# Two places of a two-block transformer with two Fourier mixing blocks: where the products with x stand, and two sums moved into matmuls

**Profile.** How to read it: one execution, slowest core, us unless ns; L and a number is a source line. 1 busy time by engine, 2 the same in 40 slices (tenths; PEclk the granted TensorE clock), 3 DMA queues, 4 the chain that set the end, 5 groups by cost and what they waited for, 6 DMA issues and landing times.

```text
span 114.5 us, 2814 instructions; the slowest of 8 cores (113.3 to 114.5 us)
## 1 busy us (share of the span) xinstructions
PE 103.2 (90%) x1078; PEld 84.1 (73%) x1078; DVE 56.9 (50%) x167; ACT 68.0 (59%) x170; POOL 39.8 (35%) x77
## 2 busy tenths in 40 slices
PE   6989997999999899998799988999989999998770
PEld 4767885886877677896587767796857789986660
DVE  5766686885611380026354879761118401147472
ACT  3759589796895453457476269979646341055810
POOL 7784999600147275003079990000003000000000
PEclk9999999999999999999999999999999999999999
DMA  3812567639999992000035674000000000000002
GB/s 90 164 48 75 151 189 205 212 100 159 377 364 301 288 314 113 9 0 0 0 106 178 194 221 104 0 0 0 6 0 0 0 6 0 0 3 0 6 0 69
DMA packets 6643, 11.59 MB, mean 101 GB/s; under 512 B 1462, under 2 KB 4990, under 8 KB 6502
## 3 DMA queue, kind: packets, MB, share of 16 engines
q1 hardware_dynamic: 5264, 8.76, 25.4%
q0 software_dynamic: 1280, 2.53, 7.7%
q10 hardware_dynamic: 86, 0.12, 0.5%
HBM read 6.65 MB, written 0.20 MB: 60 GB/s over the span
## 4 chain that ended last, share of the span: by engine, by line
PE 79%; DVE 10%; ACT 6%; issue 3%; DVEq 0%; ACTq 0%
PE bank L1077 9%; PE bank L1010 8%; PE bank L1085 7%; PE bank L1027 6%; PE bank L983 5%; PE bank L944 5%; PE bank L1093 4%; DVE neg_max L517 4%; PE bank L980 3%; PE bank L955 3%; PE bank L1098 3%; PE bank L924 3%; PE bank L1066 3%; PE bank L1041 2%; PE bank L1216 2%
## 5 line engine op out<-in xcount | busy, mean ns | idle before, releaser
L517 DVE TENSOR_REDUCE neg_max<-bank 98x2 f32<-98x392 f32 (+1 forms) x36 | 20.4, 603 | 6.1 <-PE bank L983 4.5
L742 ACT ACTIVATE PT<-bank 98x392 f32<-98x392 f32 (+1 forms) x30 | 14.5, 511 | 3.3 <-PE bank L1010 2.5
L388 POOL TENSOR_TENSOR rstd<-veps,half_pow 128x1 f32<-128x1 f32 x8 | 4.4, 555 | 29.9 <-DVE veps L472 29.8
L1010 PE MATMUL bank<-q_aug,k_aug 127*98 127x196 f32 (+1 forms) x96 | 14.5, 270 | 0.0
L1010 PEld LDWEIGHTS bank<-q_aug,k_aug 127*98 127x98 f32 (+1 forms) x96 | 11.7, 178 | 0.8 <-ACT PT L742 0.6
L1077 PE MATMUL bank<-yT,w_up 128*128 128x256 f32 (+1 forms) x48 | 10.9, 381 | 0.5 <-DVE yT L533 0.5
L983 PE MATMUL bank<-k_aug,q_aug 127*98 127x196 f32 x48 | 9.0, 286 | 1.8 <-DVE neg_max L517 1.3
L1077 PEld LDWEIGHTS bank<-yT,w_up 128*128 128x128 f32 (+1 forms) x48 | 8.9, 189 | 2.2 <-DVE yT L533 1.0
L983 PEld LDWEIGHTS bank<-k_aug,q_aug 127*98 127x98 f32 x48 | 5.8, 163 | 4.4 <-DVE neg_max L517 3.2
L770 ACT ACTIVATE hidden<-bank 128x256 f32<-128x256 f32 x12 | 4.6, 384 | 7.3 <-PE bank L1077 7.3
L291 POOL DMA_DIRECT2D q_aug<-st x12 | 6.6, 555 | 5.3 <-DVE st L499 5.3
(11 more groups left out here) (124 smaller groups left out, 199.9 us busy)
## 6 DMA issues: line engine op xcount, KB each, us to landing
w_up<-in_w_up SPq DMA_DIRECT2D x2, 768.0 KB, 9.3
w_down<-in_w_down SPq DMA_DIRECT2D x2, 576.0 KB, 10.8
w_mix<-in_w_mix SPq DMA_DIRECT2D x1, 1032.0 KB, 16.5
k_aug<-st POOLq DMA_DIRECT2D x16, 64.0 KB, 2.3
q_aug<-st SPq DMA_DIRECT2D x12, 64.0 KB, 2.5
q_aug<-st POOLq DMA_DIRECT2D x12, 64.0 KB, 2.2
q_aug<-st_r SPq DMA_DIRECT2D x12, 56.0 KB
q_aug<-st_r POOLq DMA_DIRECT2D x12, 56.0 KB, 2.4
```

The lines of the kernel that those rows point to most:

```text
L517: v.tensor_reduce(dst, src.rearrange("p (r m) -> p r m", r=2), AX.X, ALU.max, negate=True).then_inc(S["max"], 1)
L742: s.activation(PT[0:rows, p % PT_SLOTS, 0:m], bank[P2_BANK[p % 3]][0:rows, 0:m], ACT.Exp).then_inc(S["exp"], 1)
L1010: last = t_.matmul(b[0:keys, at:at + m], of(k_aug, j)[0:ROWS, e, c + keys * k:c + keys * k + keys], of(q_aug, j)[0:ROWS, e, c:c + m], star ...
```

**Timings so far.**

| what | value |
|---|---|
| time before, median of 2 runs | 116.63 us (116.56 to 116.7) |
| profiled execution, its own time | 116.3 us |
| its span on the slowest core | 114.5 us (cores 113.3 to 114.5) |
| TensorE matmuls busy | 103.2 us, 90% |
| VectorE / ScalarE / GpSimd busy | 56.9 / 68.0 / 39.8 us |
| granted TensorE clock | 0.999 to 1.0 on every core |
| chain that ended last | PE 79%, DVE 10%, ACT 6%, issue 3% |

**Computes.**

```python
# attention block, twice
out = softmax(q @ k + rel) @ v            # per head, in windows
x = x + (out @ proj_w + proj_b)
x = x + mlp(layernorm(x))

# Fourier block, twice (L2 with norm='ortho', L3 without)
xf = rfft2(x)
o1 = relu(complex_mix(xf, w1) + b1)       # block diagonal, 8 blocks of 24
o2 = softshrink(complex_mix(o1, w2) + b2, 0.01)
x = irfft2(o2) + x
```

**Modification.**

1. End of each attention block: the x product of the second token tile moves from ahead of the `o_nat` transposes to behind the first tile's projection of heads 0 to 7. The second tile's projection of those heads moves behind the last `o_tok` transposes.
2. Fourier, half p = 1 (groups 2 and 3): VectorE writes the shrunk modes straight into `xf_next` and no longer adds `xf`. TensorE instead mixes `xf` by products of their own, which accumulate into the same banks.
3. Inverse transform, first of three pieces of modes: VectorE no longer forms `RATIO * o2 + shrunk`. It makes `o2_times = RATIO * o2` ahead of time, and TensorE transforms `o2_times` and `shrunk` by products of their own into the same banks.

```diff
@@ -202,6 +202,7 @@
         both = sb("both", [128, 4, PAIRED])
         shrunk = sb("shrunk", [128, 3, C])
         o2_sum = sb("o2_sum", [128, 3, C])
+        o2_times = sb("o2_times", [FC[0], C])
         o1 = sb("o1", [128, 4, FC[0] + SLOT])
         over = sb("over", [128, 3, C])
         o2 = sb("o2", [128, 3, C])
@@ -215,7 +216,7 @@
                    z_mm=3, inv_sum=3, o_tok=3, oT_mm=3, oT=3, proj=2, x1=2, x2=2, x2_mm=4, x2_dve=2, x2_act=2,
                    up=MC, gelu=MC, down=2,
                    fwd_done=4, xf_dve=2, xf_act=2, mix1_done=4, relu_act=2, relu_dve=2, relu_next=4, first_done=1, rest_done=1,
-                   mix2_pair=2, over_pair=2, added=2, changed=2, both=2, paired=2, alone=2, shrunk=3,
+                   mix2_pair=2, over_pair=2, added=2, changed=2, both=2, paired=2, alone=2, times=1, shrunk=3,
                    first_over=1, rest_over=1, first_ready=2, rest_ready=1, inv_done=2, f_out=2)
         S = {k: sem(k) for k in PER}
         preset = sem("preset")
@@ -614,6 +615,10 @@
 
                 z = bank[SHRINK_BANK[p]][:, 0:2 * FREQ].rearrange("p (g e) -> p g e", g=2)
                 need(dve, "over_pair", 0, p + 1)
+                if p:
+                    v.scalar_tensor_tensor(out=xf_next[:, 2:4, :], in0=z, scalar=LAMBDA, in1=over_pair[:, 2:4, :],
+                                           op0=ALU.add, op1=ALU.min).then_inc(S["changed"], 1)
+                    return
                 v.scalar_tensor_tensor(out=added[:, 2 * p:2 * p + 2, :], in0=z, scalar=LAMBDA, in1=over_pair[:, 2 * p:2 * p + 2, :],
                                        op0=ALU.add, op1=ALU.min).then_inc(S["added"], 1)
                 need(dve, "xf_act", 0, p + 1)
@@ -649,16 +654,22 @@
                 if f == 0:
                     v.scalar_tensor_tensor(out=o2[0:rows, at, :], in0=src, scalar=LAMBDA, in1=over[0:rows, at, :],
                                            op0=ALU.add, op1=ALU.min).then_inc(ready, 1)
+                elif k == 0:
+                    v.scalar_tensor_tensor(out=shrunk[0:rows, at, :], in0=src, scalar=LAMBDA, in1=over[0:rows, at, :],
+                                           op0=ALU.add, op1=ALU.min).then_inc(ready, 1)
                 else:
                     v.scalar_tensor_tensor(out=shrunk[0:rows, at, :], in0=src, scalar=LAMBDA, in1=over[0:rows, at, :],
                                            op0=ALU.add, op1=ALU.min).then_inc(S["shrunk"], 1)
-                    need(dve, "shrunk", 0, k + 1)
+                    need(dve, "shrunk", 0, k)
                     v.scalar_tensor_tensor(out=o2_sum[0:rows, at, :], in0=o2[0:rows, at, :], scalar=RATIO, in1=shrunk[0:rows, at, :],
                                            op0=ALU.mult, op1=ALU.add).then_inc(ready, 1)
 
             for f in range(2):
                 for k in range(3):
                     shrink(f, k)
+                if f == 0:
+                    need(dve, "first_ready", 0, 1)
+                    v.tensor_scalar(o2_times[:, :], o2[0:FC[0], 1, :], RATIO, None, ALU.mult).then_inc(S["times"], 1)
             for t in range(TILES):
                 need(dve, "inv_done", 0, t + 1)
                 v.scalar_tensor_tensor(out=y_out[:, t, :].rearrange("p (g e) -> p g e", g=4), in0=bank[2 + t][:, 0:C].rearrange("p (g e) -> p g e", g=4),
@@ -1041,13 +1052,12 @@
                     last = t_.transpose(bank[7][0:64, TOK + 128 * t:TOK + 128 * t + 128], o_tok[:, j, t, :], ident[:, :])
                 last.then_inc(S["oT_mm"], 1)
 
-            def residual_before_proj(l):
+            def residual_before_proj(l, t):
                 if l:
-                    need(pe, "x2", l - 1, 2)
+                    need(pe, "x2", l - 1, t + 1)
                 else:
                     pe.wait_ge(ld_x, 16)
-                for t in range(TILES):
-                    t_.matmul(bank[OUT_BANK[t]][:, 0:C], ident[:, :], x[:, t, :], start=True, stop=False)
+                t_.matmul(bank[OUT_BANK[t]][:, 0:C], ident[:, :], x[:, t, :], start=True, stop=False)
 
             def rows_before_down(l):
                 pe.wait_ge(ld_rows, 16)
@@ -1058,11 +1068,11 @@
                 need(pe, "x1", l, t + 1)
                 t_.matmul(bank[DOWN_BANK[t]][:, 0:C], ident[:, :], x[:, t, :], start=False, stop=False)
 
-            def project_out(l, part):
+            def project_out(l, part, tiles):
                 need(pe, "oT", l, part + 2)
                 pe.wait_ge(ld_proj[l], 16)
                 rows = (KD, KR + 1)[part]
-                for t in range(TILES):
+                for t in tiles:
                     last = t_.matmul(bank[OUT_BANK[t]][:, 0:C], oT[0:rows, part, 128 * t:128 * t + 128], w_proj[l][0:rows, part, :],
                                      start=False, stop=(part == 1))
                     if part == 1:
@@ -1156,12 +1166,14 @@
                         if cut(U) and 3 <= U and t == 1:
                             transpose_o(l, quad(U) - 1)
                         if U == UNITS + 1 and t == 0:
-                            residual_before_proj(l)
+                            residual_before_proj(l, 0)
                         if U == UNITS + 1 and t == 2:
-                            project_out(l, 0)
+                            project_out(l, 0, (0,))
+                            residual_before_proj(l, 1)
                         if U == UNITS + 2 and t == 0:
                             transpose_out(l, QUADS - 1)
-                            project_out(l, 1)
+                            project_out(l, 0, (1,))
+                            project_out(l, 1, (0, 1))
                         if i < 2 and t < P1_TILES[i]:
                             if l or P1_TILES[0] * i + t >= EARLY:
                                 value_step(l, P1_TILES[0] * i + t)
@@ -1205,9 +1217,9 @@
                 return t_.matmul(bank[SHRINK_BANK[g // 2]][:, at:at + FREQ], w_mix[:, 0, W2 + 128 * g:W2 + 128 * g + 128], o1[:, g, 0:FREQ],
                                  start=True, stop=True)
 
-            def back(rows, at, t):
-                return t_.matmul(bank[2 + t][:, 0:C], inv[0:rows, at, 128 * t:128 * t + 128], o2_sum[0:rows, at, :],
-                                 start=(at == 1), stop=(at == 0))
+            def back(rows, at, t, modes):
+                return t_.matmul(bank[2 + t][:, 0:C], inv[0:rows, at, 128 * t:128 * t + 128], modes,
+                                 start=(modes is times), stop=(at == 0))
 
             for t in range(TILES):
                 pe.wait_ge(out_ready, t + 1)
@@ -1234,11 +1246,23 @@
             for g in range(4):
                 last = other_modes(0, g)
             last.then_inc(S["rest_done"], 1)
-            for g in range(4):
+            def mix_transform(g):
+
+                need(pe, ("xf_dve", "xf_act")[g % 2], 0, 2)
+                t_.matmul(bank[MIX1_BANK[1][g]][:, 0:FREQ], w_mix[:, 1, 128 * g:128 * g + 128], xf[:, g, :], start=True, stop=False)
+
+            def mix_next(g):
                 need(pe, "paired", 0, g // 2 + 1)
                 need(pe, "alone", 0, g // 2 + 1)
-                t_.matmul(bank[MIX1_BANK[1][g]][:, 0:FREQ], w_mix[:, 1, 128 * g:128 * g + 128], xf_next[:, g, :], start=True, stop=True)\
+                t_.matmul(bank[MIX1_BANK[1][g]][:, 0:FREQ], w_mix[:, 1, 128 * g:128 * g + 128], xf_next[:, g, :], start=(g < 2), stop=True)\
                     .then_inc(S["mix1_done"], 1)
+
+            mix_transform(2)
+            mix_next(0)
+            mix_next(1)
+            mix_transform(3)
+            mix_next(2)
+            mix_next(3)
             need(pe, "first_ready", 1, 0)
             for g in range(4):
                 need(pe, "relu_next", 0, g + 1)
@@ -1248,13 +1272,17 @@
             for g in range(4):
                 last = other_modes(1, g)
             last.then_inc(S["rest_done"], 1)
+            times = o2_times[:, :]
+            need(pe, "times", 0, 1)
+            for t in range(TILES):
+                back(FC[0], 1, t, times)
             for z in range(2):
                 need(pe, "first_ready", 1, z + 1)
                 for t in range(TILES):
-                    back(FC[0], 1 + z, t)
+                    back(FC[0], 1 + z, t, (shrunk, o2_sum)[z][0:FC[0], 1 + z, :])
             need(pe, "rest_ready", 1, 1)
             for t in range(TILES):
-                back(2 * SLOT, 0, t).then_inc(S["inv_done"], 1)
+                back(2 * SLOT, 0, t, o2_sum[:, 0, :]).then_inc(S["inv_done"], 1)
```

**After the run.** Change in run time: -0.63%.

The changed kernel took 115.69 us (median of 12 runs), and the kernel before, on the same chips, 116.45 us (median of 11). The ratio is 0.9937, with a 95% interval of 0.9916 to 0.9958: about 0.7 us less. Of the forecast sum of 1.76 us less than half arrived. In some executions one or more cores show a lower granted clock and take some per cent longer (125.12 us at 0.86 for one of the 12), and the ratios and intervals here, unlike the medians, leave these out.

A forecast was written before the change was run, and what follows sets the result against it. Latency was taken as the bound: short operations handed between TensorE, ScalarE and VectorE, TensorE partly free. The terms 0.9 + 0.56 + 0.3 = 1.76 us gave 114.9 us, forecast as 115.0 us for tight fits and queueing, range 114.4 to 115.9.

The forecast's parts named there:

- forecast sum: Ends of both attention blocks 0.9 us, addition of xf 0.56 us, inverse transform 0.3 us: 1.76 us less in all.
- this one term: Ends of both attention blocks: the o_nat transposes start about 0.45 us earlier in each, counted twice, 0.9 us.
- With one tile ahead, those products end near 36.65, and the transposes start about 0.45 us earlier.: Attention block's end: one x product fewer ahead of the o_nat transposes, division and second transposes move too, 0.45 us each block.
- VectorE's addition of `xf` replaced by two products of TensorE: Second half of xf_next: the addition leaves the chain, extra mixing products run while TensorE waits, 0.56 us.
- The sum for the inverse transform's first piece left to TensorE: Inverse transform: VectorE delivers the last piece 0.38 us sooner, TensorE then limits that piece, about 0.3 us stays.
- The way to the other side: TensorE's order: added products delay chain work, moved ones delay o_tok transposes, about 117.2 us; no chance of its own.

**Why the prediction was right in the Fourier stage and wrong at the ends of the attention blocks.**

**The main cause of the measured outcome.** The kernel became 0.7 us faster, and the whole gain comes from the Fourier stage, where TensorE's idle time took over two additions of VectorE. The stages there are 0.84 us shorter on every core: 0.57 us between the first `xf` copy and the second block's `over` (7.70 to 7.13), and 0.27 us from there to the output (3.35 to 3.08). A kernel with only the two Fourier parts (116.09 us beside 116.42) has the same two stages, 7.13 and 3.08 us. The moved x products brought nothing: with them alone the kernel took 116.4 us beside 116.42, and the stretch from the last `o_nat` copy to the GELU table load stayed at 2.81 us in both blocks. The time, 115.69 us, lies inside the forecast range of 114.4 to 115.9, but 0.7 us above the point forecast of 115.0. That is nearly all this one term, which made up 0.9 of the 1.76 us of the forecast sum and came to nothing. The kernel before came out at 116.45 us, 0.18 us under the 116.63 us that the forecast started from, which hid a little of it. The range took in the loss by its width, while the prediction had not seen the wait that caused it. So it was luck, as far as the attention blocks go, that the time fell inside.

**The step that failed: "With one tile ahead, those products end near 36.65, and the transposes start about 0.45 us earlier."** It took the end of TensorE's x products as the only thing still holding the `o_nat` transposes after the `o_nat` copy, as those ended just when the transposes' matmul began (37.14 both). But the function that issues the transposes has a second wait, for ScalarE's copy of the previous quad out of the same PSUM bank, and that copy ended at 37.00. ScalarE makes its two copies one after the other, so this one ends 0.41 us behind the `o_nat` copy. Once the transposes wrote another bank and no longer had this wait, they started 0.46 us sooner after the `o_nat` copy, each block end fell from 2.81 to 2.40 us, and the changed kernel took 114.81 us beside 116.3. The weight load's idle time of 0.27 us ahead of the transposes, marked "issue", was there in the trace before, and spoke against a queue that was simply full.

The wait cannot just be dropped. The Trainium skill, page "PSUM — Partial Sum Buffer", section "PSUM bank collisions raise a hardware error", says that two different engines must not access one bank in the same 32-partition quadrant at once, even at other columns, and that hardware reports an error and does not wait. The copy reads partitions 0 to 63 and the transposes write all 128, so by that rule the wait guards the bank and not the data. No run here made such an access; the trace agrees only in that the wait cost time, and that another bank freed it, by 0.20 us a block with both x products ahead of the transposes and 0.40 us with one.

**VectorE's addition of `xf` replaced by two products of TensorE: right.** Forecast 0.56 us, measured 0.57 us. The addition was one link in a chain of short VectorE operations on which TensorE and ScalarE both waited: from the VectorE operation ahead of it to the one behind it took 1.05 us, and without it 0.49 us. The two products that replace it load their weights at 104.59 and 105.55 in the kernel after, while TensorE would be idle, and the last half's mixing still starts 0.05 us after VectorE's last operation for it, as before.

**The sum for the inverse transform's first piece left to TensorE: right.** Forecast 0.3 us of the 0.38 us that VectorE saves, measured 0.27 us. As forecast, two more products fill TensorE's former wait of 0.97 us for that sum, and its last piece then stands slightly behind the sum that it needs: this sum ends 0.39 us sooner after ScalarE's last `over` of 96x384 (2.67 to 2.28 us), and 0.27 us of that reach the output.

**The way to the other side**, that the four added products delay work on the chain and the moved ones delay the second transposes, those of the divided result `o_tok`, did not occur. Its 117.2 us does not follow from its own terms: four products of 0.3 us on the 116.63 us that the forecast starts from would give 117.8. The second half of it shows a little where the transposes start sooner, in another bank: the moved x product then holds the `o_tok` transposes, and 0.05 us of the 0.46 us are lost.

**What the stages gave and what the time shows.** The stages' sums were 0.84 us for the change and 1.66 us with the other bank as well; the ratios make it about 0.73 and 1.33 us, and only 0.35 us for the Fourier parts alone. Two things on record account for most of the difference. First, the time is that of the slowest core, and the cores differ by up to 1.1 us in the stretch ahead of the first block's end and by 0.3 to 0.5 us between the blocks, against 0.01 to 0.02 us in the stages changed. The mean span of all 8 cores, over the runs that the ratios count, blurs less. It fell from 114.09 to 113.34 us with the Fourier parts alone, to 114.04 us with the x products alone, and from 113.98 to 112.38 us with the change and the other bank: 0.75, 0.05 and 1.60 us, beside 0.84, 0.00 and 1.66 us in the stages. Second, the time is longer than the span of its slowest core, by 1.82 and 1.84 us on average in the kernel before (in its two series of runs) and by 1.81 and 1.83 us in those without the Fourier parts, but by 2.01 to 2.06 us in those with them. So about 0.2 us comes back outside the cores' spans wherever the Fourier parts are in. What it is was not tried, and stays open.

**What to carry to other kernels.**

Before moving work out of an instruction's way, list every wait of that instruction in the code, and set the end of each beside its start in the trace. Two releasers that end close together hide one another. Here, taking one x product from ahead of the transposes gave 0.00 us a block, taking away the wait on the bank gave 0.20 us, and both together gave 0.41 us. Waits on a PSUM bank count, although no data flows through them, and another bank, where one is free, takes them away. A VectorE addition whose result only feeds a matmul can be left to accumulation in PSUM where TensorE is idle just then, as twice here, for 0.57 and 0.27 us.

**What the runs showed of the hardware.**

The block ends and the two Fourier stages repeat to 0.01 or 0.02 us on all 8 cores and in every trace, so a change of 0.2 us is plain in a stage of one trace while the kernel's time needs many runs to show it. And one release is slower than two others that can be set beside it: from the end of ScalarE's copy of the previous quad, `oT`, to the weight load of the held transposes it takes 0.11 us, in the kernels before and after alike, while from the last quad's `oT` copy to the projection's weight load (39.00 to 39.05 before) and from the `o_nat` copy to the transposes in another bank it takes about 0.05 us. Why was not tried.
